# Three waits of GpSimd's adds removed, and one split moved from ScalarE to VectorE, in a transformer kernel of seven stages

## The diff under test

It removes three waits of GpSimd for the end of the centring (`xn_done`), in front of the wide adds of the three stages. In the opening stage it also drops ScalarE's second evacuation of the queries; the high part is now made on VectorE, by masking the low 12 bits of the whole value, after the centring of the next pass, and GpSimd's subtraction waits for that (`high_done`). Last, GpSimd's adds in the opening stage now wait for all four constants of the stage and no longer for the state term alone. The opening stage is `open_full`, the first hunk belongs to `close_window`, the second to `close_attention`.

```diff
--- before.py
+++ after.py
@@ -1505,7 +1505,6 @@
                 if n + 2 < BATCH:
                     root(n + 2)
                 if n + 4 < BATCH:
-                    pool.wait_ge(xn_done, n + 3)
                     add_bias(n + 4)
                 if 0 <= n < BATCH:
                     new_part(n, 0)
@@ -1924,7 +1923,6 @@
                 pool.wait_ge(var_done, n + 1)
                 nc.gpsimd.tensor_tensor(rstd[:, :], var_eps[:, :], minus_half[:, :], ALU.pow).then_inc(rstd_done, 1)
                 if n + 2 < BATCH:
-                    pool.wait_ge(xn_done, n + 1)
                     add_bias(n + 2)
 
         @block.scalar
@@ -2112,11 +2110,11 @@
         stats_done, mean_done, _, var_done, rstd_done, xn_done = norm_sems(s)
         const_in, half_set = s.sem("const_in"), s.sem("half_set")
         z_in, x1_in, x2_out = (s.sems(k, BUFS) for k in ("z_in", "x1_in", "x2_out"))
-        pre_done, h_done, x2_done, t_full, t_read, q_full, q_read, low_done = (
-            s.sem(k) for k in ("pre_done", "h_done", "x2_done", "t_full", "t_read", "q_full", "q_read", "low_done"))
+        pre_done, h_done, x2_done, t_full, t_read, q_full, q_read, high_done, low_done = (
+            s.sem(k) for k in ("pre_done", "h_done", "x2_done", "t_full", "t_read", "q_full", "q_read",
+                               "high_done", "low_done"))
         parts_out = s.sems("parts_out", 2)
-        cu_in = s.sem("cu_in")
-        CONSTS = 3
+        CONSTS = 4
         block = ctx.enter_context(nc.Block())
 
         @block.sync
@@ -2139,7 +2137,7 @@
                         sp.dma_start(d["q1"][n][2 * c + gg].rearrange("m r q -> r m q"),
                                      parts[n % 2][c][64 * gg:64 * gg + 64, :, :]).then_inc(parts_out[n % 2], 16)
 
-            sp.dma_start(cu[:, :, :].rearrange("p i f -> p (i f)"), d["cu"]).then_inc(cu_in, 16)
+            sp.dma_start(cu[:, :, :].rearrange("p i f -> p (i f)"), d["cu"]).then_inc(const_in, 16)
             loads(0)
             sp.dma_start(wq[:, :, :], d["wq1"].rearrange("(c p) n -> p c n", p=P)).then_inc(const_in, 16)
             sp.dma_start(bq[:, :], d["bq1"]).then_inc(const_in, 16)
@@ -2162,7 +2160,7 @@
         def _(pool):
             nc.gpsimd.memset(minus_half[:, :], -0.5).then_inc(half_set, 1)
             pool.wait_ge(half_set, 1)
-            pool.wait_ge(cu_in, 16)
+            pool.wait_ge(const_in, 16 * CONSTS)
 
             def add_state(n):
                 pool.wait_ge(z_in[n % BUFS], 16 * (n // BUFS + 1))
@@ -2170,7 +2168,7 @@
 
             def low_parts(n):
                 for c in range(KC):
-                    pool.wait_ge(q_read, KC * n + c + 1)
+                    pool.wait_ge(high_done, KC * n + c + 1)
                     nc.gpsimd.tensor_tensor(parts[n % 2][c][:, 1, :], whole[n % 2][c][:, :], parts[n % 2][c][:, 0, :],
                                             ALU.subtract).then_inc(low_done, 1)
 
@@ -2209,10 +2206,6 @@
                     if n >= 2:
                         act.wait_ge(low_done, KC * (n - 2) + c + 1)
                     nc.scalar.activation(whole[n % 2][c][:, :], qbank[2 * (n % 2) + c][:, :], ACT.Identity,
-                                         bias=bq[:, c:c + 1])
-                    if n >= 2:
-                        act.wait_ge(parts_out[n % 2], 64 * (n // 2))
-                    nc.scalar.activation(parts[n % 2][c][:, 0, :].bitcast(F32R), qbank[2 * (n % 2) + c][:, :], ACT.Identity,
                                          bias=bq[:, c:c + 1]).then_inc(q_read, 1)
 
             open_gate(0)
@@ -2252,10 +2245,21 @@
                                                   ALU.subtract, ALU.mult)
                 ins.then_inc(xn_done, 1)
 
+            def high_parts(n):
+                for c in range(KC):
+                    dve.wait_ge(q_read, KC * n + c + 1)
+                    if n >= 2:
+                        dve.wait_ge(parts_out[n % 2], 64 * (n // 2))
+                    nc.vector.tensor_scalar(parts[n % 2][c][:, 0, :].bitcast(U32), whole[n % 2][c][:, :].bitcast(U32),
+                                            HIGH_BITS, None, ALU.bitwise_and).then_inc(high_done, 1)
+
             for n in range(BATCH):
                 add(n)
                 measure(n)
                 centre(n)
+                if n > 0:
+                    high_parts(n - 1)
+            high_parts(BATCH - 1)
 
         @block.tensor
         def _(pe):
```

## What the kernel has to compute

```python
x = x + _L0_xattn_ref(_layernorm(x), ctx_1024, ctx_1024, ...)          # windowed attention, 16 heads
x = x + _L0_ffn_ref(_layernorm(x), ...)                                # gated recurrence, then tanh(x wo + c uo + bo)
x = x + _L1_xattn_ref(_layernorm(x), ctx_1024, ctx_1024, mask, ...)    # full attention over 1601 keys
x = x + _L1_ffn_ref(_layernorm(x), ...)                                # 8 experts, the best 2 of each token

def _layernorm(x, axis=-1, eps=1e-05):
    m = jnp.mean(x, axis=axis, keepdims=True)
    v = jnp.var(x, axis=axis, keepdims=True)
    return (x - m) / jnp.sqrt(v + eps)
```

## Baseline

| | before |
|---|---|
| time, median of 3 | 4872.19 us (4869.76 to 4876.46) |
| profiled execution: time, span | 4876.46 us, 4874.6 us |
| granted TensorE clock, mean | 0.956 of full speed |
| busy PE, DVE, ACT, POOL | 93%, 74%, 58%, 27% |

### Its profile

How to read it: one execution, slowest core, us unless ns; L and a number is a source line. 1 busy time by engine, 2 the same in 40 slices (tenths; PEclk the granted TensorE clock), 3 DMA queues, 4 the chain that set the end, 5 groups by cost and what they waited for, 6 DMA issues and landing times. The chain is left out here.

```text
span 4874.6 us, 82321 instructions
## 1 busy us (share of the span) xinstructions
PE 4556.2 (93%) x28528; PEld 2715.4 (56%) x28528; DVE 3620.2 (74%) x8718; ACT 2842.8 (58%) x5219; POOL 1331.2 (27%) x940
## 2 busy tenths in 40 slices
PE   8979978997699999999999999999999758999998
PEld 5546646885244444444444444444443547988897
DVE  8978865554468888888888888888886475555554
ACT  4535542223437777777777777777777213444443
POOL 7910002223620110101101101101010224666665
PEclk9989988998879999999999999999998878999999
DMA  6666653223844333343342443333321651333332
GB/s 204 197 170 189 185 154 113 87 70 123 274 94 81 50 69 73 66 82 69 57 76 57 83 80 51 69 74 66 69 49 23 184 162 33 66 83 65 64 66 38
DMA packets 248371, 471.09 MB, mean 97 GB/s; under 512 B 56584, under 2 KB 149384, under 8 KB 247936
## 3 DMA queue, kind: packets, MB, share of 16 engines
q1 hardware_dynamic: 217872, 426.43, 35.6%
q0 software_dynamic: 26720, 38.36, 4.7%
q10 hardware_dynamic: 3360, 0.98, 0.1%
HBM read 240.15 MB, written 144.94 MB: 79 GB/s over the span
## 5 line engine op out<-in xcount | busy, mean ns | idle before, releaser
L1205 DVE TENSOR_REDUCE full_peak<-full_item 128x1 f32<-128x512 f32 (+2 forms) x3392 | 2026.8, 655 | 332.2 <-PE full_item L1267 323.4
L1181 ACT ACTIVATE full_prob<-full_score 128x512 f32<-128x512 f32 (+1 forms) x3328 | 1745.7, 602 | 396.8 <-PE full_score L1277 381.2
L1267 PE MATMUL full_item<-full_kst,full_qst 49*128 49x512 f32 (+1 forms) x4096 | 1170.3, 404 | 8.4 <-DMA full_kst<-full_high 5.6
L1277 PE MATMUL full_score<-full_qst,full_kst 51*128 51x512 f32 (+1 forms) x3328 | 1021.5, 434 | 1.2 <-ACT full_prob L1181 1.2
L1267 PEld LDWEIGHTS full_item<-full_kst,full_qst 49*128 49x128 f32 x4096 | 618.8, 188 | 602.3 <-DVE full_peak L1205 538.1
L1287 PE MATMUL full_value<-full_prob,full_vaug 128*17 128x512 f32 x6656 | 884.5, 603 | 0.6 <-ACT full_prob L1181 0.4
L1277 PEld LDWEIGHTS full_score<-full_qst,full_kst 51*128 51x128 f32 (+1 forms) x3328 | 503.7, 183 | 367.8 <-ACT full_prob L1181 297.7
L1120 POOL TENSOR_TENSOR full_low<-full_low,full_keep 128x1601 f32<-128x1601 f32 x32 | 115.8, 3620 | 1997.9 <-ACT full_low L1155 1997.9
L2505 ACT ACTIVATE moe_h<-moe_hbank,moe_b 128x384 f32<-128x384 f32 (+1 forms) x320 | 199.7, 624 | 442.0 <-PE moe_hbank L2676 401.9
L2686 PE MATMUL moe_ybank<-moe_w_both,moe_h_high 128*128 128x512 f32 x1088 | 386.7, 396 | 0.0
L2539 DVE TENSOR_TENSOR moe_h_low<-moe_h,moe_h_high 128x384 fp32r<-128x384 f32 (+1 forms) x320 | 194.6, 618 | 221.1 <-ACT moe_h_high L2495 208.7
(11 more groups left out here) (299 smaller groups left out, 6796.0 us busy)
## 6 DMA issues: line engine op xcount, KB each, us to landing
full_kst<-full_high SPq DMA_DIRECT2D x256, 200.1 KB
full_ctxT<-in_ctxT SPq DMA_DIRECT2D x16, 1601.0 KB, 8.1
full_kst<-full_low SPq DMA_DIRECT2D x128, 200.1 KB
win_qst<-scratch_q SPq DMA_DIRECT2D x384, 64.0 KB, 2.8
full_qst<-scratch_q SPq DMA_DIRECT2D x384, 64.0 KB
scratch_attn<-win_raw SPq DMA_DIRECT2D x64, 256.0 KB
scratch_q<-open_parts SPq DMA_DIRECT2D x64, 256.0 KB, 3.8
scratch_attn<-full_raw SPq DMA_DIRECT2D x64, 256.0 KB, 2.2
```

Of the source, the lines that this page charges most:

```text
L1181: nc.scalar.activation(prob_of(s, h, kt)[0:rows, :], score[score_bank(u)][0:rows, :], ACT.Exp, scale=SCALE).then_inc(score_read, 1)
L1205: nc.vector.tensor_reduce(peak[s.par][:, hq:hq + len(qts), c], src, AX, ALU.max).then_inc(item_read, 1)
L1267: ins = nc.tensor.matmul(ps[:, at:at + z - a], qst[s.slot][rows, h // 2, qt * P:(qt + 1) * P].bitcast(F32R), kst[s.slot][rows, h // 2, a:z ...
L1277: nc.tensor.matmul(score[score_bank(u)][0:z - a, :], kst[s.slot][rows, h // 2, a:z].bitcast(F32R), qst[s.slot][rows, h // 2, :].bitcast(F3 ...
```

## Expected

The prediction took each stage's normalisation chain, GpSimd's power, VectorE's centring, TensorE's transposes, to bound the kernel where nothing hides a delay. It summed 34 + 23 + 21 = 78 us more, so 4950 us, 8 times in 10 between 4905 and 4982.

## Measured

New time over old: 1.0096, so slower.

| | before | after |
|---|---|---|
| time, median of 4 | 4871.23 us | 4915.59 us |
| ratio, 95% interval | | 1.0096 (1.0082 to 1.0109) |
| span of the profiled execution | 4874.6 us | 4922.6 us |
| granted TensorE clock, mean | 0.956 | 0.953 |

The change made the kernel 44 us slower; the two profiled executions, one of each kernel, differ by 48.0 us. Their spans divide by stage as follows. A stage is counted from its first transfer to that of the next (the opening stage from the first transfer of its z to the first matmul of full attention, the last closing stage to the gather indices of the experts).

The account below looks back on a forecast made before the run.

Parts of the forecast that it names:

- Step 1: All three stages: GpSimd's wide add shuts VectorE out, so the centring loses about 2.4 us each time.
- Step 2: Last closing stage: nothing hides the centring's delay from TensorE's transposes, 14 x 2.4 = 34 us more.
- Step 3: First closing stage: the centring's delay holds TensorE, 14 x 2.1 = 29 us, put at 23 for idle time regained.
- Step 4: Opening stage: add, centring, masks and VectorE's add form one chain, 1.0 to 2 us a pass, about 21 us.
- The rival that did not come: VectorE's four operations beat the add; closing stages lose nothing, opening passes gain 0.7 us; about 4861 us; faster 0.07.

## Afterwards

### Why the direction was right and the size too large

The change takes away three waits that kept a wide GpSimd add from starting until VectorE had centred its rows, and moves a split from ScalarE to VectorE; the prediction was 4950 us, 78 more, with a range of 4905 to 4982. Measured were 4915.59 us, 44 more, in the lower part of the range. The direction held, and so did the collision of GpSimd's add with the centring; one stage of the three that it charged pays almost nothing, one pays for another reason, and the size was 1.8 times too large.

**The cause.** Without the wait, the add is next in GpSimd's queue when the power ends, which is also what releases the centring. It starts 0.06 us earlier and shuts VectorE out until it is done: the centring takes 3.40 us instead of 1.38. In the last closing stage TensorE's transposes wait for that centring and nothing else fills the pass, so a pass goes from 7.46 to 9.48 us or more. With that one wait taken out of the kernel before, the stage took 283.8 us, against 247.0 to 253.0 where nothing in it was changed, and the kernel took 4907.66 us against 4874.57 (1.0076 times, 1.0058 to 1.0094). This is 31 us or more of the 44. That the length of the add sets the wait is shown by halving it, which leaves half of the stage's rows without their bias: with that stage's wait out and an add of 1.27 instead of 2.35 us, the centring took 2.32, the pass 8.40, and the kernel 4881.68 us.

**Step 1, "the centring loses about 2.4 us": right in kind, 2.02 in size.** The first centring operation starts 0.06 us into the add, and about 0.3 us of the waiting is hidden; 3.40 less 1.38 is 2.02. The Trainium skill says, in "SBUF — State Buffer", section "SBUF: two separate sides", that VectorE in a 2-port mode, or with two SBUF inputs against a GpSimd operation that reads SBUF, shares a port pair with GpSimd under an exclusive lock: who starts first has it "for the whole instruction", the other blocks. The traces agree: the add keeps its 2.35 us while VectorE's first operation takes up to 2.43. They also show that VectorE's turn ends with each of its instructions: where only the opening stage's wait was taken out, two subtractions of GpSimd got in among the four operations of one centring, which then lasted 5.29 us.

**Step 2, "34 us in the last closing stage": 31.2 measured.** The prediction charged 14 centrings with 2.4 us each. Thirteen collided, at 2.02 us, which is 26 us. The rest fits the clock: in seven passes TensorE ran part of its work at the lower level, 1.2 GHz (in one, transposes of 1.80 us instead of 1.10, after it had waited 2.15 us for the centring, and a granted clock of 0.83 over 10 us). Such passes took 10.0 to 11.4 us, 9 us in all above 9.48. Against that, the kernel before had lost 8 us in three passes around a reciprocal of 3.35 us on VectorE, with its own clock at 0.70 and 0.79, and the kernel after lost 4 in one such pass. With the halved add TensorE waited 1.07 us, every 10 us stretch from 3830 to 3960 was at 1.00, and the passes stayed at 8.40. That the longer wait is what brought the clock down is argued from this; no run changed the clock alone. So the errors, 14 times 2.4 for 13 times 2.02 and no clock, nearly cancelled, and that the term came out close is luck.

**Step 3, "23 us in the first closing stage": wrong, about 2.** The prediction took the transposes that start 0.1 us after the end of the centring for its readers. They are not: in this stage a pass centres the rows of sequence n+2 and transposes those of n+1, as the program says and as the kernel after shows, with transposes at 913.43 and the centring still running until 915.39. A neighbour in time was read as a cause. With that wait alone taken out the centrings took 3.44 us, the pass stayed 24.90, the stage grew by 2 to 3 us, and the one execution of the kernel took 4874.52 us against a median of 4873.41. This step holds most of the error, 21 of 34 us.

**Step 4, "21 us in the opening stage": 13.3, and for another reason.** The prediction added up, as one serial chain, what of GpSimd and VectorE excludes each other, and put the two masks that make the high part on VectorE at 0.86 us more. The runs say otherwise. The wait taken out alone cost the stage 25.0 us (kernel 4893.74 us, 1.0041 times), the split moved alone 7.3 us in the stage and no measurable time in the kernel (1.0002 times, 0.9993 to 1.0012), and both together with the new wait for constants 13.3. They don't add up because the split brings a wait of its own: the masks stand behind the centring in VectorE's queue and the subtractions wait for the masks, so these can no longer slip in front of the centring. Where only that was put back, by a wait in front of the subtractions, the cost of the stage fell from 25.0 to 10.3 us (169.6 instead of 184.3, and the kernel from 4893.74 to 4877.62 us). What the sum left out is that GpSimd's work is free while VectorE measures (2.0 us a pass, statistics and what follows), and dear while it centres: with the wait alone out, GpSimd stood idle behind the measuring for 41.8 us, against 7.0 before. About 3 us of the 13.3 lie in the start, by the trace alone: the add waits for all four constants and first starts 8.1 us after the stage's first transfer of z instead of 4.6, and the second centring begins after 24.7 us instead of 19.4, of which 2.0 is the first collision. The granted clock of the stage fell as well, from 0.90 to 0.80 between 1200 and 1320 us; what it adds was not separated.

**The rival that did not come.** The prediction's way to a faster kernel was that VectorE's four operations win against the add. In the steady passes they never did: GpSimd's add, next in its own queue, starts 0.06 us before the centring that waits for the power.

### What to carry to other kernels

A wait that no data asks for can still be worth its place: between GpSimd and VectorE it decides in which of VectorE's operations a long GpSimd instruction falls, those that it blocks (here scalings and adds from SBUF) or those that it leaves alone (here statistics, and adds with an operand in PSUM, the memory that holds TensorE's results: 1.29 us a pair with GpSimd's add beside most of it, 1.28 without). Put the long GpSimd instruction behind the link that the next engine waits for, and count its length, here less 0.3 us, as the price of starting it 0.06 us ahead. Before a delay is charged, look up which pass its reader belongs to: the same 2 us a pass cost 31 us in one stage and about 2 in another, where the transposes were a pass behind.

### What the runs showed of the hardware that I had not expected

The runs with the longer stall also lost TensorE clock in steady passes, the run with the shorter one did not. With only the last closing stage's wait out, the 10 us stretches from 3850 to 3920 read 0.83, 1.00, 1.00, 1.00, 0.83, 1.00 and 0.81, with the halved add 1.00 in all seven. The kernel before, without any collision, read 1.00, 0.70, 0.79 and then 1.00 four times.

What a GpSimd add leaves alone is seen in the kernel before, where VectorE's pair of adds with a PSUM operand runs beside it:

```profile
3889.67 1.29 DVE L1975 TENSOR_TENSOR cfull_x<-cfull_obank,cfull_res 128x512 f32<-128x512 f32 x2
...
3889.84 2.40 POOL L1919 TENSOR_TENSOR cfull_res<-cfull_res,cfull_bo 128x1024 f32<-128x1024 f32 x1 [1.50 <-DVE cfull_xn L1997]
```
